# First relation pass of a graph network: the work of each counted window dealt out in 13 slots on all engines

## The diff under test

In the first pass TensorE, VectorE and ScalarE now walk through 40 windows of 13 slots. A slot of TensorE has the tile-sum groups that are due by an even share (180 groups over 520 slots), one pair of counted steps of this window, and two of the 25 dense products of the window before; the pair products come in slots 2 and 5. ScalarE moves one bank in each slot, and its two spreading copies of each half, one after the other before, stand two slots apart. VectorE's comparison of the second half stands in slot 2 and that of the next window's first half in slot 9. The second pass is dealt out in the same manner over 39 windows, without counting. Ahead of the first pass the search for steps uses four banks one query after another, instead of six banks at once, and the placement masks `phot` lie in another buffer, so that they are built once instead of once for each pass.

```diff
-        phot = HT[:, 2 * R * SP_:2 * R * SP_ + NWT * P].rearrange("p (k n) -> p k n", n=P)
-        prow = HT[:, 2 * R * SP_ + NWT * P:2 * R * SP_ + (NWT + 2) * P].rearrange("p (j d) -> p j d", d=P)
+        phot = invdeg[:, S:S + NWT * P].rearrange("p (k n) -> p k n", n=P)
+        prow = HT[:, 2 * R * SP_:2 * R * SP_ + 2 * P].rearrange("p (j d) -> p j d", d=P)
...
+        def find(q, *marks):
+            T.need(*marks)
+            for j in range(4):
                 for c in (0, 1):
-                    m = nc.tensor.matmul(pb[b + j][:, 0:SH], digits[:, q, c, :], at_tile[:, c, j * SH:(j + 1) * SH],
+                    m = nc.tensor.matmul(pb[4 + j][:, 0:SQ], digits[:, q, c, :], at_tile[:, c, j * SQ:(j + 1) * SQ],
                                          start=(c == 0), stop=(c == 1))
-            found.append(T.did(m))
-        A.need(found[2])
-        A.did(A.after().activation(halves_of_steps(stephr), bank[:, 0:2, 0:SH], ACT.Copy))
-        V.did(V.after(found[0]).tensor_tensor(halves_of_steps(match), bank[:, 4:6, 0:SH], halves_of_steps(iota_s),
-                                              ALU.is_equal))
-        V.did(V.after(found[1]).scalar_tensor_tensor(out=halves_of_steps(steplo), in0=bank[:, 6:8, 0:SH], scalar=1.0,
-                                                     in1=halves_of_steps(match), op0=ALU.add, op1=ALU.mult))
-        lod = V.did(V.after().tensor_scalar(steplo, steplo, 1.0, None, ALU.subtract))
+            return T.did(m)
+
+        m = find(0, m)
+        m = V.did(V.after(m).tensor_tensor(quarters_of_steps(match), of_steps, quarters_of_steps(iota_s), ALU.is_equal))
+        m = find(1, m)
+        m = V.did(V.after(m).scalar_tensor_tensor(out=quarters_of_steps(steplo), in0=of_steps, scalar=1.0,
+                                                  in1=quarters_of_steps(match), op0=ALU.add, op1=ALU.mult))
+        A.need(find(2, m))
+        found = A.did(A.after().activation(quarters_of_steps(stephr), of_steps, ACT.Copy))
+        V.did(V.after().tensor_scalar(steplo, steplo, 1.0, None, ALU.subtract))
...
-        def count_steps(w, half):
-            nc.tensor.wait_ge(onehot_n, 2 * w + half + 1)
-            for k in range(RUN):
-                s = half * RUN + k
-                q = w * RUN + s // 2
-                if s % 2 == 0 and q >= 3:
-                    nc.tensor.wait_ge(evict_n, q - 2)
+        def count_steps(w, j):
+            q = w * RUN + j
+            if q >= 3:
+                nc.tensor.wait_ge(evict_n, q - 2)
+            for s in (2 * j, 2 * j + 1):
+                half, k = s // RUN, s % RUN
+                if k == 0:
+                    nc.tensor.wait_ge(onehot_n, 2 * w + half + 1)
                 m = nc.tensor.matmul(pb[q % 3][:, s % 2 * HR:(s % 2 + 1) * HR], ehot[:, half, k, 0:P],
                                      ehot[:, half, k, P:P + HR], start=True, stop=True)
-                if s % 2:
-                    m.then_inc(step_n, 1)
-            if half == 0:
-                m.then_inc(used_n, 1)
-
-        def window_product(p, w, lo, hi):
+                if s == RUN - 1:
+                    m.then_inc(used_n, 1)
+            m.then_inc(step_n, 1)
+
+        def window_product(p, w, j):
             z = p * NW + w
-            if lo == 0:
+            if j == 0:
                 if p == 0:
                     nc.tensor.wait_ge(evict_n, RUN * (w + 1))
                 else:
                     nc.tensor.wait_ge(s_load[w % 2], 16 * (w // 2 + 1))
                 if z:
                     nc.tensor.wait_ge(zout_n, z)
-            for h in range(lo, hi):
+            for h in range(2 * j, min(2 * j + 2, HI)):
                 m = nc.tensor.matmul(pb[4][:, 0:SW * R].rearrange("p (s r) -> p s r", r=R), H[:, h, :],
                                      counts[:, w % 2, :, h * R:(h + 1) * R], start=(h == 0), stop=(h == HI - 1))
-            if hi == HI:
+            if j == RUN - 1:
                 m.then_inc(dense_n, 1)
...
+        def groups_due(p, v, j):
+            steps = (NW + 2 - p) * RUN
+            return range((v * RUN + j) * TAIL * PER // steps, (v * RUN + j + 1) * TAIL * PER // steps)
+
         def tensor_of_first():
-            for i in range(TAIL):
-                v = STEP_AT.get(i, NW + 9)
-                sum_tiles(0, i, *GROUPS[0])
-                if v < NW:
-                    count_steps(v, 0)
-                if last_of_pair(v - 2):
-                    rows_of_pairs(0, (v - 2) // WT)
-                sum_tiles(0, i, *GROUPS[1])
-                if v < NW:
-                    count_steps(v, 1)
-                if last_of_pair(v - 2):
-                    sum_pairs(0, (v - 2) // WT)
-                sum_tiles(0, i, *GROUPS[2])
-                if 1 <= v <= NW:
-                    window_product(0, v - 1, 0, RUN)
-                sum_tiles(0, i, *GROUPS[3])
-                if 1 <= v <= NW:
-                    window_product(0, v - 1, RUN, HI)
+            for v in range(NW + 2):
+                for j in range(RUN):
+                    for n in groups_due(0, v, j):
+                        sum_tiles(0, n // PER, *GROUPS[n % PER])
+                    if v < NW:
+                        count_steps(v, j)
+                    if 1 <= v <= NW:
+                        window_product(0, v - 1, j)
+                    if last_of_pair(v - 2) and j == 2:
+                        rows_of_pairs(0, (v - 2) // WT)
+                    if last_of_pair(v - 2) and j == 5:
+                        sum_pairs(0, (v - 2) // WT)
 
         def tensor_of_second():
-            for i in range(TAIL):
-                v = STEP_AT.get(i, NW + 9)
-                sum_tiles(1, i, *GROUPS[0])
-                if last_of_pair(v - 1):
-                    rows_of_pairs(1, (v - 1) // WT)
-                sum_tiles(1, i, *GROUPS[1])
-                if v < NW:
-                    window_product(1, v, 0, RUN)
-                if last_of_pair(v - 1):
-                    sum_pairs(1, (v - 1) // WT)
-                sum_tiles(1, i, *GROUPS[2])
-                if v < NW:
-                    window_product(1, v, RUN, HI)
-                sum_tiles(1, i, *GROUPS[3])
+            for v in range(NW + 1):
+                for j in range(RUN):
+                    for n in groups_due(1, v, j):
+                        sum_tiles(1, n // PER, *GROUPS[n % PER])
+                    if v < NW:
+                        window_product(1, v, j)
+                    if last_of_pair(v - 1) and j == 2:
+                        rows_of_pairs(1, (v - 1) // WT)
+                    if last_of_pair(v - 1) and j == 5:
+                        sum_pairs(1, (v - 1) // WT)
...
+        def add_group(p, n, place):
+            i, c = n // PER, n % PER
+            if c == 0:
+                compare_round(p, i + 1)
+                place[:] = places(offrow[0:1, i, :], 0, U)
+            lo, hi = GROUPS[c]
+            add_tiles(p, i, lo, hi, place[lo:hi])
+
         def vector_of_first():
+            place = []
             compare_steps(0, 0)
-            compare_steps(0, 1)
-            for i in range(TAIL):
-                v = STEP_AT.get(i, NW + 9)
-                compare_round(0, i + 1)
-                place = places(offrow[0:1, i, :], 0, U)
-                for lo, hi in GROUPS[0:2]:
-                    add_tiles(0, i, lo, hi, place[lo:hi])
-                if v + 1 < NW:
-                    compare_steps(v + 1, 0)
-                if last_of_pair(v - 2):
-                    add_pairs(0, (v - 2) // WT)
-                add_tiles(0, i, *GROUPS[2], place[GROUPS[2][0]:GROUPS[2][1]])
-                if v + 1 < NW:
-                    compare_steps(v + 1, 1)
-                add_tiles(0, i, *GROUPS[3], place[GROUPS[3][0]:GROUPS[3][1]])
+            for v in range(NW + 2):
+                for j in range(RUN):
+                    for n in groups_due(0, v, j):
+                        add_group(0, n, place)
+                    if v < NW and j == 2:
+                        compare_steps(v, 1)
+                    if last_of_pair(v - 2) and j == 5:
+                        add_pairs(0, (v - 2) // WT)
+                    if v + 1 < NW and j == 9:
+                        compare_steps(v + 1, 0)
 
...
-        def spread_steps(w, half):
+            place = []
+            for v in range(NW + 1):
+                for j in range(RUN):
+                    for n in groups_due(1, v, j):
+                        add_group(1, n, place)
+                    if last_of_pair(v - 1) and j == 5:
+                        add_pairs(1, (v - 1) // WT)
+
+        def spread_lo(w, half):
             if w:
                 nc.scalar.wait_ge(*((step_n, RUN * w) if half else (used_n, w)))
             s = w * SW + half * RUN
             nc.scalar.activation(ehot[:, half, :, 0:P], steplo[:, s:s + RUN].unsqueeze(2).to_broadcast([P, RUN, P]), ACT.Copy)
+
+        def spread_hr(w, half):
+            s = w * SW + half * RUN
```

(71 more changed lines are left out.)

## The computation

```python
def _rgcn_layer(x, W, SW, b, src, dst, rel):      # W: 8 relations x 128 x 128
    xt = jnp.einsum('nd,rde->rne', x, W)
    msg = xt[rel, src]
    agg = jax.ops.segment_sum(msg, dst, num_segments=x.shape[0])
    return jax.nn.relu(agg + x @ SW + b)
x = _rgcn_layer(entity_emb, w1, sl1, b1, src, dst, edge_type)
x = _rgcn_layer(x, w2, sl2, b2, src, dst, edge_type)
```

## The kernel as it stood

| what | value |
|---|---|
| time, median of 3 runs (range) | 3917.94 us (3917.43 to 3923.53) |
| the profiled execution's own time; its span | 3920.01 us; 3918.6 us |
| mean granted TensorE clock over the span | 0.881 of full speed |
| busy: TensorE, VectorE, ScalarE, GpSimd | 79%, 61%, 32%, 51% |
| first gather of the first relation pass | 2197.7 us |
| counting products, first and last start | 2237.9 and 3043.8 us |
| last gather of the second relation pass | 3906.8 us |

### One profiled run, no edit

How to read it: one execution, slowest core, us unless ns; L and a number is a source line. 1 busy time by engine, 2 the same in 40 slices (tenths; PEclk the granted TensorE clock), 3 DMA queues, 4 the chain that set the end, 5 groups by cost and what they waited for, 6 DMA issues and landing times.

```text
span 3918.6 us, 52163 instructions
## 1 busy us (share of the span) xinstructions
PE 3106.6 (79%) x16678; PEld 2386.9 (61%) x16678; DVE 2396.2 (61%) x3939; ACT 1247.4 (32%) x2681; POOL 1989.9 (51%) x2077
## 2 busy tenths in 40 slices
PE   5666698999688888888873788787878878878886
PEld 3555544555466666665652477776767568778784
DVE  7777677445798888988887554445454433333333
ACT  2334402000244443443342465656566210000000
POOL 4000000000577777777742465656565467777776
PEclk8787798999799998999885889898999989889885
DMA  4444573644444545445420454444444646565552
GB/s 131 202 197 193 231 309 149 253 198 198 118 116 114 114 115 113 116 114 115 114 66 19 168 189 155 168 164 156 176 156 177 228 157 217 189 217 190 193 212 64
DMA packets 236209, 633.91 MB, mean 162 GB/s; under 512 B 59204, under 2 KB 179506, under 8 KB 221088
## 3 DMA queue, kind: packets, MB, share of 16 engines
q1 hardware_dynamic: 170632, 494.18, 34.0%
q0 software_dynamic: 65312, 136.39, 13.6%
HBM read 412.69 MB, written 217.68 MB: 161 GB/s over the span
## 4 chain that ended last, share of the span: by engine, by line
PE 47%; POOL 21%; issue 10%; ACT 9%; DMA 8%; DVE 4%; DVEq 0%; ACTq 0%; SPq 0%; POOLq 0%
POOL round_buffers L1068 20%; PE sums L1795 17%; PE sums L739 10%; DMA edge_buffers<-rel_table,relidx 6%; PE sums L1767 6%; PE sums L651 3%; ACT count_windows L1936 3%; PE sums L647 3%; ACT edge_hots L1926 2%; PE sums L1609 2%; POOL edge_buffers L1752 2%; ACT edge_hots L1925 2%; PE sums L1778 1%; DVE trio L1875 1%; PE sums L656 1%
## 5 line engine op out<-in xcount | busy, mean ns | idle before, releaser
L1752 POOL DMA_INDIRECT edge_buffers<-rel_table,relidx x1222 | 1156.9, 947 | 603.9 <-issue 273.4
L1068 POOL DMA_INDIRECT round_buffers<-xs_t,srcs x806 | 765.7, 950 | 572.5 <-DMA xd_t<-round_buffers 327.1
L1875 DVE TENSOR_TENSOR trio<-trio,sums 128x128 f32 x1242 | 357.4, 288 | 796.8 <-PE sums L1767 612.3
L1795 PE MATMUL sums<-count_windows,H 128*128 128x208 f32 x3800 | 753.1, 359 | 0.0
L1795 PEld LDWEIGHTS sums<-count_windows,H 128*128 128x128 f32 x3800 | 722.8, 206 | 3.2
L1767 PE MATMUL sums<-edge_buffers 128*128 128x128 f32 x2340 | 403.2, 315 | 165.2 <-DMA edge_buffers<-rel_table,relidx 117.3
L1767 PEld LDWEIGHTS sums<-edge_buffers 128*128 128x128 f32 x2340 | 349.0, 217 | 203.4 <-DMA edge_buffers<-rel_table,relidx 127.6
L1944 ACT ACTIVATE trio<-sums 128x208 f32<-128x208 f32 x76 | 43.5, 572 | 897.2 <-PE sums L1795 862.8
L1212 ACT ACTIVATE trio<-sums 128x128 f32 x806 | 223.8, 278 | 280.8 <-PE sums L1190 204.7
L888 POOL IOTA trio<- 128x806 int32 x1 | 0.8, 805 | 604.9 <-ACT H L537 604.9
L1112 PE MATMUL sums<-round_buffers,ident 128*128 128x408 f32 x620 | 278.9, 534 | 26.6 <-DMA round_buffers<-xs_t,srcs 24.1
(11 more groups left out here) (361 smaller groups left out, 4571.6 us busy)
## 6 DMA issues: line engine op xcount, KB each, us to landing
step_counts<-count_windows SPq DMA_DIRECT2D x38, 2600.0 KB
count_windows<-step_counts SPq DMA_DIRECT2D x38, 2600.0 KB
chunk_and_window<-adj SPq DMA_DIRECT2D x10, 5600.0 KB, 16.0
round_buffers<-xd_t SPq DMA_DIRECT2D x806, 68.0 KB
adj_chunk<-adj SPq DMA_DIRECT2D x9, 5600.0 KB, 16.4
adj<-adj_window SPq DMA_DIRECT2D x11, 3850.0 KB, 11.4
adj<-chunk_and_window SPq DMA_DIRECT2D x10, 3850.0 KB, 10.9
rel_table<-table_stages SPq DMA_DIRECT2D x50, 512.0 KB, 2.6
```

The costliest lines, as they stand in the source:

```text
L1068: nc.gpsimd.indirect_dma_start(rows[r % RING][:, k * RW:(k + 1) * RW], None, xs_t[:, :], bass.IndirectOffsetOnAxis(ap=srcs[:, t:t + 1], ax ...
L1752: nc.gpsimd.indirect_dma_start(slot(p * IG + i, k), None, rel_t[p][:, :], bass.IndirectOffsetOnAxis(ap=relidx[:, i * U + k:i * U + k + 1], ...
L1795: m = nc.tensor.matmul(pb[4][:, 0:SW * R].rearrange("p (s r) -> p s r", r=R), H[:, h, :], counts[:, w % 2, :, h * R:(h + 1) * R], start=(h ...
L1875: nc.vector.tensor_tensor(held, held, part_of(g)[:, j * P:(j + 1) * P], ALU.add).then_inc(added_n, 1)
```

## On the chip

The kernel now needs 3.7% less time.

The kernel now takes 3776.27 us (median of 4 runs, 3770.99 to 3777.35), against 3920.74 us before on the same chips (median of 4 runs): a ratio of 0.9632, 95% interval 0.9613 to 0.965. One of those four runs, 4291.65 us, was disturbed and is left out of the ratio; the other three have a median of 3917.94 us. The profiled execution has a span of 3769.6 us, against 3918.6.

What follows compares the result with a forecast made beforehand. GpSimd's gathers were taken as the floor: 611 first-pass gathers need 764 us instead of about 905, so at most 141 us can go. Some 85%, 120 us, was expected, giving 3800 us, range 3768 to 3850.

Steps and rivals of the forecast that it cites:

- first cause: First relation pass: TensorE stands 121.2 us in 700 before counting products until ScalarE has moved the banks before them out.
- the share of the possible gain: First relation pass: some 85% of the at most 141 us is won, 120 us.
- small bubbles: First pass: waits remaining at the dense bank's hand-over and at a 2.38 us comparison needed four slots after its copies start.
- its own cap: First-pass gathers: 611 need 764 us where they spend about 905, so at most 141 us can go.
- The floor: First pass: GpSimd's gathers, 0.94 us plus 0.30 us of issue, about 1.25 us each, 764 us for 611.
- the waits vanish under tile sums and dense products: First pass: with dealt-out slots a bank has three slots to be emptied, so both sources of TensorE's wait are covered.
- the serial search: Ahead of the first pass: the search for steps, now serial, costs a few us.
- ScalarE's two copies: First pass, each half window: a further 3.4 us passes while ScalarE finishes spreading copies of 1.58 and 2.36 us.
- worst case: First pass: copies and comparisons miss their slots, TensorE waits 4 us more in each of 38 windows, about 3940 us; slower 0.05.

## Looking back

### Why the prediction was right, and where its reason was too narrow

- **The size.** The forecast was 3800 us with a range of 3768 to 3850; 3776.27 us was measured. Direction and first cause were right. The mis-sized term was the share of the possible gain: 85% of 141 us was expected, and the gathers of the first pass went from 904.7 to 764.2 us, so all of it, 140.5 us, came. The forecast took 15% off for small bubbles that would remain, at the hand-over of the bank of the dense products and in front of the comparison. They did remain, as TensorE's waits of 8.0 and 31.2 us in 600, and cost nothing: once GpSimd is the slower one, a stand of TensorE that ends before the ring of gathered tiles is full delays no gather. Two of its numbers do not add up: the lower end of the range, 3768 us, lies about 10 us under its own cap, and 4 us in each of 38 windows are 152 us, which give 3952 us from the expected 3800, or 3931 from the cap, and not 3940.
- **The floor was right, and shown.** The forecast said that GpSimd, at 0.94 us a gather and 0.30 us between two, would set the pace once TensorE no longer held it. After the change it issues 80 or 81 gathers per 100 us in both passes. With 12 of the 25 dense products of each window left out, TensorE's busy time in 600 us fell from 536.54 to 452.77 us and the kernel took 3774.26 us, the same. The 0.94 us are not the moving of the data: in the kernel before, rows land a median of 2.5 us after issue. The Trainium skill, Perfetto Trace Analysis, DMA Instruction — SWDGE (GPSIMD), says that the recorded end of such a gather is when its descriptors have been generated, not when the data is there; the trace agrees by the 2.5 us beside 0.94.
- **The first half of the cause was right.** The forecast saw TensorE stand because 13 counting products in a row run over three banks that ScalarE empties one by one. Before the change TensorE stood 105.7 us in 600 for this, after it not at all. With the counting put back into two bursts per window, and all else as changed, the kernel took 4017.67 us, and TensorE waited 146.4 us in 600 for those moves.
- **The reason was too narrow: it left out the adds that stand behind VectorE's comparison.** The forecast knew the comparison only as something that the counting products might wait for; it took it that the waits vanish under tile sums and dense products once the work alternates. With the old rounds kept and only TensorE's order made to alternate, the kernel took 3969.63 us, 53 us more than before. Emptying the bank of the dense products ahead of ScalarE's copies as well removed a wait of 82.5 us in 600 and gave nothing, 3981.37 us, since TensorE then waited 129.0 us in 600 for adds of tile sums. VectorE works in its written order: it stood up to 8.8 us in front of a comparison whose operand ScalarE was still copying, the adds stood behind it, and TensorE has only two banks for tile sums. Moving the two comparisons on VectorE, and nothing else, took 207.9 us off: 3773.48 us.
- **The main cause, then.** The gain is 140.5 us of gathers that GpSimd issues sooner, 482 instead of 391 in 600 us, because TensorE now frees their slots as fast as GpSimd can fill them, one each 1.25 us. TensorE can do so when two couplings through few banks are loose at once: counting pairs stand apart from each other (three banks, ScalarE), and few groups of tile sums fall into the time that VectorE's comparison blocks the adds (two banks). In the kernel before only the first one held TensorE (105.7 us in 600, against 5.9 us for the adds); the second comes up as soon as the first alone is loosened. With whole rounds of tile sums in a slot, which tightens the second and leaves the counting pairs apart, the changed kernel took 3980.73 us; with the comparisons only two slots earlier it took 3788.75 us.
- **What did not matter.** The old first pass beside all other parts of the change took 3917.73 us, a ratio of 1.0001 to the kernel before (0.9991 to 1.001), so the setup, the masks built once and the second pass in slots are worth nothing that can be measured. The forecast's few microseconds for the serial search did not appear. With ScalarE's two copies next to each other the changed kernel took 3773.29 us: they were part of the wait in the old order, as the forecast said, but where the pairs are dealt out they need not be split. Nor is the grain of 13 slots needed: rounds with four groups of tile sums, pairs and dense products alternating between them and the comparisons moved, are as fast.
- **The other side.** The forecast's worst case, waits of 4 us in each window and 3940 us, did not come, but it was near by: four of the runs with one order out of step took 3970 to 4018 us, slower than before the change.
- **The clock adds to a long stand.** Before the change the granted clock in the first pass was 0.91 of full speed, after it 0.98, over 2300 to 2900 us. In the kernel before, TensorE stood 3.40 us for ScalarE up to 2519.90 us, and then:

```profile
2519.90:2522.50 2.60, 2.46 (x16) 1.76 (x17) 2.21 (x2) 2.60 (x7) 0.30 (x1) 0.85 0.09 25
2522.50:2525.50 3.00, 3.00 (x12) 2.93 (x11) 0.87 (x3) 3.00 (x2) 2.39 (x3) 0.56 0.92 381
```

  (columns: us, busy PE, PEld, DVE, ACT, POOL, then granted clock, DMA share, GB/s). In the run that alternated on TensorE and emptied the bank of the dense products early, TensorE stood 4.19 us for the adds. Its clock was at half speed (0.50, the 1.2 GHz level) for the 3.2 us after, and the next four records of dense products took 1.64 us, where four take 0.89 us at full clock:

```profile
2508.00:2512.20 4.20, 0.03 (x1) 0.00 (x0) 3.19 (x5) 1.88 (x4) 1.40 (x2) 0.99 1.05 400
2512.20:2515.40 3.20, 3.18 (x12) 2.91 (x13) 2.71 (x5) 0.50 (x1) 1.81 (x2) 0.50 0.28 96
```

  The Trainium skill, TensorE: Matmul & The Clock Gate, HAM oscillation — how this bites in real kernels, describes this for waits on DMA: a stand of TensorE brings the slow clock back, and the next piece of work begins slow. The trace agrees, by the 0.50 behind the stand. The forecast did not count it; it makes a stand of 4 us cost more than 4 us. How much of the 140.5 us came from the clock, no run separates.
- **Left open.** Whether moving VectorE's comparisons in the kernel before, with its counting bursts kept, gives a part of the gain was not tried. Nor was the run with the comparisons moved tried without the early emptying of the bank of the dense products, so the worth of that third hand-over by itself is not shown.

### What to carry to other kernels

Where engines hand work to each other through two or three banks, the written orders of all of them are one schedule: before moving work on one engine, look at what stands behind each waiting instruction on the others, and put an instruction that waits for a long copy behind the work that is ready. A run that removes the visible wait and gets slower has not refuted the wait; read which wait took its place. And find the next floor from a stage that already runs at it: the second pass issued its 611 gathers in 762.3 us before the change, and the first pass came down from 904.7 to 764.2 us.

### What was not expected of the hardware

TensorE with half of its dense work left out ran at a granted clock of 0.89 over 2300 to 2900 us, where the full work ran at 0.98. With less to do it stands more often, 145.5 us in 600 instead of 63.1, and what it does takes longer: a record of a tile sum took a mean of 304 ns instead of 280, one of a dense product 388 ns instead of 352. So busy time is no measure of slack here. 790 records of dense products fewer took 117.8 us off their busy time, but TensorE's busy time as a whole fell by only 83.8 us (536.54 to 452.77), as the tile sums took 20.9 us more and the counting products 14.7 us more.
